# Computing each token tile with one expert: tokens sorted by expert on the chip

## The edit

A new function gives every pair of token and chosen expert a slot in a list sorted by expert, each expert's part beginning at a multiple of 128, and writes down which expert each tile of 128 slots belongs to. The token rows are scattered to a buffer in HBM by slot number, read back a tile at a time, turned, computed with the weights of that tile's expert (whose number is read into a register), written to HBM, and gathered again per token at the end, where the gate is applied. There are 23, 23 and 15 tiles in layers 1, 2 and 3, a count that is enough for any choice of the tokens; layer 1 also has 8 tiles for the shared expert. All eight experts' weights stay on the chip in split form. The loops over experts become straight code over tiles. An earlier stage fills the buffer with zeros. Cut to its core:

```diff
+TILES_MAX = 23
...
+def choose_slots(core, router, tiles, bias=None, experts=8, first=2, by_score=False):
...
+                pe.wait_ge(summed, 1)
+                pe.matmul(count_ps[:, 0:NT * E], upper[:, :], chosen[:, :, :], start=True, stop=False)
+                pe.matmul(count_ps[:, 0:NT * E], core.ones[:, :], sums[:, 0:NT, :], start=False, stop=True)
+                pe.matmul(count_ps[:, NT * E:(NT + 1) * E], core.ones[:, :], sums[:, NT, :], start=True,
+                          stop=True).then_inc(counted, 1)
...
+                chain(dve.tensor_reduce(rank[:, :, :], above[:, :, :, :], AX.X, ALU.add))
+                chain(dve.tensor_scalar(chosen[:, :, :], rank[:, :, :], float(first) - 0.5, None, ALU.is_lt))
...
+                chain(dve.tensor_copy(counts[:, :], count_ps[:, NT * E:(NT + 1) * E]))
+                chain(dve.tensor_tensor(reached[:, :, :], counts[:, :].unsqueeze(2).broadcast_to([P, E, E]),
+                                        steps[:, :].unsqueeze(1).broadcast_to([P, E, E]), ALU.is_gt))
+                chain(dve.tensor_reduce(filled[:, :], reached[:, :, :], AX.X, ALU.add))
+                chain(dve.tensor_tensor(reached[:, :, :], lower[:, :, :], filled[:, :].unsqueeze(1).broadcast_to([P, E, E]),
+                                        ALU.mult))
+                chain(dve.tensor_reduce(begin[:, :], reached[:, :, :], AX.X, ALU.add))
+                chain(dve.tensor_tensor(end[:, :], begin[:, :], filled[:, :], ALU.add))
+                chain(dve.tensor_tensor(passed[:, 0:tiles, :], order[:, 0:tiles].unsqueeze(2).broadcast_to([P, tiles, E]),
+                                        end[:, :].unsqueeze(1).broadcast_to([P, tiles, E]), ALU.is_ge))
+                chain(dve.tensor_reduce(expert[:, 0:tiles], passed[:, 0:tiles, :], AX.X, ALU.add))
+                chain(dve.tensor_scalar(core.tile_expert[:, 0:tiles], expert[0:1, 0:tiles], float(E - 1), None, ALU.min))
+                chain(dve.scalar_tensor_tensor(out=place[:, :, :], in0=over_tile(begin[:, :]), scalar=float(P),
+                                               in1=count_ps[:, 0:NT * E].rearrange("p (t e) -> p t e", t=NT),
+                                               op0=ALU.mult, op1=ALU.add))
+                for k in range(first):
+                    for what, out in ((place, slot), (prob, core.slot_gate)):
+                        chain(dve.scalar_tensor_tensor(out=picked[:, :, :], in0=rank[:, :, :], scalar=float(k),
+                                                       in1=what[:, :, :], op0=ALU.is_equal, op1=ALU.mult))
+                        chain(dve.tensor_reduce(out[:, :, k], picked[:, :, :], AX.X, ALU.add))
+                chain(dve.tensor_copy(core.slot_id[:, :, 0:first], slot[:, :, :]))
...
+def routed_feed_forward(core, up, down, hidden, tiles, func, first=2, paired=False, shared=False, up_bias=None,
+                        down_bias=None, gamma=None, add_norm=False):
...
+    n_dense = NT if shared else 0
+    N = n_dense + tiles
+    RING = 2
...
+    slices = [("up", c, part) for c in range(DC) for part in range(parts)] + [("down", g, 0) for g in range(NG)]
+    NS = len(slices)
+    sources = ([0] if shared else []) + [e + bool(shared) for e in range(E)]
+    homes = ([E - 1] if shared else []) + list(range(E))
+    NW = len(sources)
+    def weights_before(i):
+        if i < n_dense:
+            return 1
+        return bool(shared) + min(i - n_dense, E - 1) + 1
+    def weights_in(i):
+        if i < 0:
+            return [0, 1]
+        if shared and i + 2 >= NW - 1:
+            return [NW - 1] if i == NT else []
+        return [i + 2] if i + 2 < NW else []
...
+        w_up_high = s.sb("w_up_high", [P, E, DC, wide], F16)
+        w_up_low = s.sb("w_up_low", [P, E, DC, wide], F16)
+        w_down_high = s.sb("w_down_high", [P, E, NF, D], F16)
+        w_down_low = s.sb("w_down_low", [P, E, NF, D], F16)
...
+            @block.sync
+            def _(sp):
+                def load_weights(w):
+                    for j, sl in enumerate(slices):
+                        n = w * NS + j
+                        if n >= RING:
+                            sp.wait_ge(w_low_done, n - RING + 1)
+                        kind, k, part = sl
+                        for m, a, b in runs_of(sl):
+                            if kind == "up":
+                                src = d[up][sources[w], k * P:(k + 1) * P, part * hidden:(part + 1) * hidden]
+                                sp.dma_start(raw[0:m, n % RING, a:b], src).then_inc(raw_in[n % RING], 16)
+                            else:
+                                f0 = groups[k][0] + a // D
+                                src = d[down][sources[w], f0 * P:f0 * P + (b - a) // D * m, :]
+                                sp.dma_start(raw[0:m, n % RING, a:b].rearrange("p (f m) -> p f m", m=D),
+                                             src.rearrange("(f p) m -> p f m", p=m)).then_inc(raw_in[n % RING], 16)
+                def load_rows(i):
+                    r = i - n_dense
+                    sp.wait_ge(x_turned, r - 1)
+                    sp.dma_start(x_rows[:, r % 2, :], d["slots"][r * P:(r + 1) * P, :]).then_inc(x_in[r % 2], 16)
...
+                for i in range(-1, N):
+                    if i >= 0 and n_dense + 2 <= i + 2 < N:
+                        load_rows(i + 2)
+                    for w in weights_in(i):
...
+                        load_weights(w)
...
+            @block.gpsimd
+            def _(pool):
+                for t in range(NT):
+                    for k in range(first):
+                        pool.indirect_dma_start(
+                            out=d["slots"], out_offset=bass.IndirectOffsetOnAxis(ap=core.slot_id[:, t, k:k + 1], axis=0),
+                            in_=core.xn[:, t, :], in_offset=None).then_inc(scattered, 16)
+                pool.wait_ge(scattered, 16 * n_scattered)
+                for k in range(2):
+                    pool.dma_start(x_rows[:, k, :], d["slots"][k * P:(k + 1) * P, :]).then_inc(x_first[k], 16)
+                def low_parts(i):
+                    for g, group in enumerate(groups):
+                        pool.wait_ge(hid_done, NG * i + g + 1)
+                        if i >= 2:
+                            pool.wait_ge(out_done, i - 1)
+                        for m, f1, f2 in rows_of(group):
+                            full = hid[0:m, i % 2, f1:f2, :]
+                            done = pool.tensor_tensor(hid_low[0:m, i % 2, f1:f2, :], full, upper_half(m, i % 2, f1, f2),
+                                                      ALU.subtract)
+                        done.then_inc(hid_split, 1)
+                def keep_rows(r):
+                    pool.wait_ge(y_ready, r + 1)
+                    pool.dma_start(d["slot_out"][r * P:(r + 1) * P, :], y_rows[:, r % 2, :]).then_inc(y_kept[r % 2], 16)
+                for i in range(N):
+                    low_parts(i)
+                    if i - 1 >= n_dense:
+                        keep_rows(i - 1 - n_dense)
+                keep_rows(tiles - 1)
+                for r in range(2):
+                    pool.wait_ge(y_kept[r], 16 * ((tiles + 1 - r) // 2))
+                for t in range(NT):
+                    for k in range(first):
+                        pool.indirect_dma_start(
+                            out=got[k][:, t, :], out_offset=None, in_=d["slot_out"][0:tiles * P, :],
+                            in_offset=bass.IndirectOffsetOnAxis(ap=core.slot_id[:, t, k:k + 1], axis=0)).then_inc(gathered[t], 16)
...
+                def weight(buf, i, n, a, b, m=P):
+                    if i < n_dense:
+                        return buf[0:m, E - 1, n, a:b]
+                    return buf[0:m, bass.ds(which[i], 1), n, a:b].rearrange("p e f -> p (e f)")
+                def up_tile(i):
+                    pe.wait_ge(w_low_done, NS * weights_before(i))
+                    pe.wait_ge(x_split, i + 1)
+                    for g, group in enumerate(groups):
+                        banks = ([up_ps[2 * g], up_ps[2 * g + 1]] if paired else [up_ps[(NG * i + g) % 4]])
+                        if paired and i >= 1:
+                            pe.wait_ge(hid_done, NG * (i - 1) + g + 1)
+                        if not paired and NG * i + g >= 4:
+                            pe.wait_ge(hid_done, NG * i + g - 3)
+                        for part in range(parts):
+                            for f in group:
+                                a, w = pieces[f]
+                                a += part * hidden
+                                out = banks[part][0:w, (f - group[0]) * P:(f - group[0] + 1) * P]
+                                for c in range(DC):
+                                    high = weight(w_up_high, i, c, a, a + w)
+                                    low = weight(w_up_low, i, c, a, a + w)
+                                    pe.matmul(out, high, x_high[:, i % 2, c, :], start=(c == 0), stop=False)
```

(212 more changed lines are left out.)

237 lines of the change are left out of this document (231 added, 6 removed).

## The computation

```python
# layer 1: hidden 1024, 1 shared and 8 routed experts, K = 2, gelu
for i in range(E_SHARED):
    shared_out = shared_out + _expert(x, shared_up[i], shared_down[i])
probs = jax.nn.softmax(jnp.einsum('bsh,he->bse', x, router_w), axis=-1)
top_k_prob, top_k_idx = jax.lax.top_k(probs, K)
onehot = jax.nn.one_hot(top_k_idx, E_ROUTED, dtype=x.dtype)
gates = jnp.einsum('bsk,bske->bse', top_k_prob, onehot)
for e in range(E_ROUTED):
    y = _expert(x, routed_up[e], routed_down[e])
    routed_out = routed_out + gates[..., e:e + 1] * y
return shared_out + routed_out + x
# layer 2: hidden 704, value * silu(gate), 8 experts, 2 per token
h = jnp.einsum('bsd,ehd->bseh', xn, w_up)
val, gate = jnp.split(h, 2, axis=-1)
y = jnp.einsum('bseh,edh->bsed', val * jax.nn.silu(gate), w_down)
yk = jnp.take_along_axis(y, ids[..., None], axis=2)
return jnp.sum(yk * c[..., None], axis=2) + skip
# layer 3: hidden 1024, 8 experts, 1 per token, with biases
h = jax.nn.silu(jnp.einsum('btd,edh->bteh', x, W1) + b1)
o = jnp.einsum('bteh,ehd->bted', h, W2) + b2
return jnp.sum(o * top1_mask[..., None], axis=2) * top1_weight
```

## The kernel as it stood

| | before |
|---|---|
| time, median of 3 runs | 5388.11 us |
| profiled execution: its own time / its span | 5393.81 us / 5392.0 us |
| TensorE busy (share of the span) | 4669.1 us (87%) |
| VectorE / ScalarE / GpSimd busy | 3107.3 / 2477.0 / 2298.6 us |
| HBM read / written | 208.73 / 28.54 MB |
| instructions | 110240 |

### One profiled run, no edit

The page is one execution under the profiler, slowest core; times in us unless marked ns, Lnnn a source line. Parts: engine busy times, 40 slices in busy tenths (PEclk is TensorE's granted clock), DMA queues, the critical chain, the costliest instruction groups (busy, mean ns, idle before and its releaser), DMA issues. The chain is left out here.

```text
span 5392.0 us, 110240 instructions
## 1 busy us (share of the span) xinstructions
PE 4669.1 (87%) x43448; PEld 3242.6 (60%) x43448; DVE 3107.3 (58%) x6688; ACT 2477.0 (46%) x5391; POOL 2298.6 (43%) x2306
## 2 busy tenths in 40 slices
PE   5788888867999979699889999579979999987898
PEld 3466666764666658555556666345536666676565
DVE  4667765445666655344466666555556666654443
ACT  1566665113666642255356656222225666511554
POOL 1477776002666640133246666123316666600332
PEclk9899999768999976699989999689989999866899
DMA  1533331003334410111133443011013443200110
GB/s 49 160 116 121 123 120 62 6 5 84 99 100 111 107 36 0 43 39 47 45 87 101 114 111 90 12 49 48 32 53 107 108 106 102 56 11 3 55 47 31
DMA packets 238296, 376.95 MB, mean 70 GB/s; under 512 B 87696, under 2 KB 154616, under 8 KB 237626
## 3 DMA queue, kind: packets, MB, share of 16 engines
q1 hardware_dynamic: 237888, 371.31, 24.2%
HBM read 208.73 MB, written 28.54 MB: 44 GB/s over the span
## 5 line engine op out<-in xcount | busy, mean ns | idle before, releaser
L1834 DVE TENSOR_REDUCE cross_top_parts<-cross_score_ps 128x1 f32<-128x512 f32 (+3 forms) x1536 | 844.9, 570 | 512.4 <-PE cross_score_ps L1558 510.0
L1534 POOL TENSOR_TENSOR cross_probs_low<-cross_probs 128x512 f16<-128x512 f32 (+1 forms) x768 | 657.5, 880 | 962.1 <-ACT cross_probs L1760 961.8
L1534 POOL TENSOR_TENSOR cross_probs_low<-x_norm_t 128x512 f16<-128x512 f32 (+1 forms) x768 | 659.0, 880 | 340.2 <-ACT x_norm_t L1760 339.8
L2196 PE MATMUL ffn_up_ps<-ffn_xnt_high,ffn_w_up_high 128*128 128x512 f16 x992 | 389.9, 393 | 150.1 <-POOL ffn_w_up_low L2153 83.8
L2299 DVE TENSOR_TENSOR ffn_hid_low<-ffn_hid_piece,ffn_hid_high 128x512 f16<-128x512 f32 (+1 forms) x384 | 384.9, 1009 | 199.1 <-ACT ffn_hid_piece L2251 99.8
L1573 PE MATMUL cross_weight_ps<-cross_q_parts,cross_k_rows 98*128 98x128 f16 (+3 forms) x4992 | 469.6, 226 | 33.3 <-issue 12.5
L1558 PE MATMUL cross_score_ps<-cross_k_rows,cross_q_parts 33*128 33x512 f16 (+3 forms) x1280 | 436.8, 347 | 30.8 <-DVE cross_top_parts L1834 16.4
L1573 PEld LDWEIGHTS cross_weight_ps<-cross_q_parts,cross_k_rows 98*128 98x128 f16 (+3 forms) x4992 | 344.1, 101 | 175.9 <-issue 106.9
L2214 PE MATMUL ffn_out_ps<-ffn_w_down_high,ffn_hid_high 128*128 128x256 f16 (+1 forms) x1536 | 419.7, 273 | 8.2 <-DVE ffn_hid_low L2299 8.2
L2214 PE MATMUL ffn_out_ps<-ffn_w_down_low,ffn_hid_high 128*128 128x256 f16 (+1 forms) x1536 | 418.4, 272 | 0.0
L2214 PE MATMUL ffn_out_ps<-ffn_w_down_high,ffn_hid_low 128*128 128x256 f16 (+1 forms) x1536 | 418.4, 272 | 0.0
(11 more groups left out here) (307 smaller groups left out, 10829.7 us busy)
## 6 DMA issues: line engine op xcount, KB each, us to landing
cross_k_rows<-cross_k_high SPq DMA_DIRECT2D x768, 100.1 KB, 2.2
cross_k_rows<-cross_k_low SPq DMA_DIRECT2D x384, 100.1 KB, 2.2
cross_ctx_high<-kept_ctx_high SPq DMA_DIRECT2D x45, 800.5 KB
cross_ctx_low<-kept_ctx_low SPq DMA_DIRECT2D x45, 800.5 KB
x_res<-in_ctx SPq DMA_DIRECT2D x48, 512.0 KB, 4.1
cross_ctx<-in_ctx_t SPq DMA_DIRECT2D x15, 1601.0 KB, 7.6
kept_ctx_high<-cross_ctx_high SPq DMA_DIRECT2D x16, 800.5 KB, 10.7
kept_ctx_low<-cross_ctx_low SPq DMA_DIRECT2D x16, 800.5 KB, 11.9
```

What stands on the lines that cost most here:

```text
L1534: pool.tensor_tensor(probs_low[u % 2][0:m, t0:t0 + k, :], probs[u % 2][0:m, t0:t0 + k, :], upper_half(m, u % 2, t0, t0 + k), ALU.subtract) ...
L1834: dve.tensor_reduce(top_parts[:, u % 2, n:n + 1], score_ps[n % 2][:, 0:w], AX.X, ALU.max).then_inc(part_found, 1)
L2196: mm = pe.matmul(bank[0:w, :], wp[:, c, part * hidden + a:part * hidden + a + w], xp[:, c, h * BANK:(h + 1) * BANK], start=(c == 0 and j = ...
```

## A guess before measuring

TensorE was taken to bound the three expert stages; layer sums of 400, 372 and 225 us plus 36 for slot arithmetic gave 1,033 against 1,224 us, 190 less: 5,200 us, range 5,050 to 5,400.

## On the chip

Change in run time: -5.9%.

The changed kernel takes 5066.1 us (median of 4 runs, 5064.39 to 5067.16) against 5386.67 us for the kernel before beside it: a ratio of 0.9405 with a 95% interval of 0.9388 to 0.9421, so 321 us less. The profiled execution has a span of 5065.0 us.

A forecast was written before the change was run, and what follows sets the result against it.

The forecast's parts named there:

- The main cause: Expert stages of layers 1 to 3, bound by TensorE: token tiles cut from 72, 64 and 64 to 31, 23 and 15.
- the price of a tile: Expert stages: 7.7 us for a tile of layers 1 and 3, 9.4 us in layer 2, plus 2 us allowed.
- the fill of the slot buffer: Zeros written to the slot buffer in an earlier stage; the prediction gave this transfer no time.
- Weights: First tiles of each expert stage: 15 us per expert (18 in layer 2), six tiles at that pace.
- Slot arithmetic: Computing the slots for the three expert stages: 36 us added in all.
- Start: Before the first tile, two experts' weights arrive: 28, 30 and 28 us in layers 1, 2 and 3.
- Gather: Behind each layer's last tile, not hidden: 16 transfers at 2.2 us are 35 us; 40, 40 and 20 us summed.
- The scatter: Token rows to the slot buffer: 8 or 16 small transfers, hidden behind the arrival of the weights.
- The base: The three expert stages before the change, taken as 1,224 us together.
- The way to a slower kernel: Register-addressed products do not overlap, 0.226 us each: three stages some 1,470 us, kernel about 5,600 us; slower given 0.17.

## Looking back

### Why the prediction was right, and where it was not

The forecast was 5,200 us, 190 less than before, in a range of 5,050 to 5,400 us; the outcome is 5066.1 us, 321 less. The direction and its cause held. That the outcome lies inside the range is luck: two errors of opposite sign met. A tile was priced too high, and a transfer that fills a buffer was not priced at all. With that transfer made fast the kernel took 4984.75 us, below the range.

**The main cause.** The number of token tiles fell from 72, 64 and 64 to 31, 23 and 15, and TensorE set the pace of the expert stages before (busy 88 to 94% of their windows). After, it does so in 349 of the 828 us of the three expert parts, and the arrival of the weights paces another 295 us; the chain of waits shows that for layer 3, and in layers 1 and 2 ScalarE's waits for landings, 49 and 51 us, point to it. With layer 3 computing 64 tiles in the new form its stage took 582.4 us, against 237.4 us with 15 and 434.5 us before. So a tile costs 7.04 us, more than the 6 us that 128 tokens of one expert cost before (a window of 383 us for 64), and the whole gain of layer 3 is in the tiles that are not computed. For layers 1 and 2 this is an estimate from the same traces: 72 and 64 tiles at 7.0 and 8.8 us would take over 500 us each, more than their stages took before (467.8 and 459.1 us).

**The step that failed: the price of a tile.** The prediction took 0.1 us for an up product of 128 columns by dividing the busy time of a row of the cross attention by its count (469.6 us for 4,992 products), and so 7.7 us for a tile of layers 1 and 3 and 9.4 us for one of layer 2, and it allowed 2 us more for reading the expert's number and for hand-overs: 9.7 and 11.4 us. The trace after has 6.9 to 7.0 and 8.8 us. At full granted clock, with the expert a constant, an up product starts 0.056 us after the last one, about a quarter of the 0.22 us that a product of 512 columns took before. The products of the cross attention are that close too: in the trace before, eight of them take 0.62 us together.

```profile
1330.56 0.62 PE L1573 MATMUL cross_weight_ps<-cross_q_parts,cross_k_rows 98*128 98x128 f16 x8
```

That is seven gaps of 0.056 us and the full length of the last, 0.22 us. The 4,992 products stand in 1,012 such groups of 1 to 21, and the full length at the end of each is what raises the quotient to 0.094 us. Down products follow every 0.11 us, near the 0.12 us taken, and reading and using the expert's number cost 1.4 us a tile in layer 3 and 1.8 us in layer 2, near the 2 us allowed. By the prediction the tiles computed after the last weights have arrived cost 25 x 9.7 + 17 x 11.4 + 9 x 9.7 = 524 us; in the trace those windows last 149, 142 and 58 us, 349 together. Of these 174 us of gain not seen, some 114 are the price of a tile. The other 60 come from their number: about 45 tiles were left for those windows where the prediction had 51, as more than six tiles of each layer were computed while weights still arrived.

**The term that was left out: the fill of the slot buffer.** The prediction did not price the transfer that fills the buffer with zeros. It lengthened the stage of layer 0 that holds it from 43.0 to 129.1 us, since the stage waits for it and it ran at a DMA share of 0.06, one of 16 DMA engines' worth, at 26 GB/s, with its 23 tiles as the outermost dimension. With the dimension of 128 rows outermost it took 12.3 us and the kernel 4984.75 us, so 81 us of the change's gain were lost here. The Trainium skill, page DMA: Bandwidth & Descriptors, section "Why a DMA increments its semaphore by 16 and not by 1", says that the number of engines is the largest one up to 16 that divides the slowest dimension of both sides; 23 allows only one, 128 allows 16. The trace agrees, with a DMA share of 0.06 in the one order and 0.95 in the other.

**The terms that held.** Weights: forecast were 15 us for an expert (18 in layer 2) through a ring of two buffers that weights land in; the tiles that wait for them come every 12.5 us (16.3), and these windows last 105, 108 and 82 us where 90, 108 and 90 were forecast, though with about 10, 7 and 7 tiles in place of six each. Slot arithmetic: forecast 36 us; from the normalisation to the start of the expert part the three stages need 123 us in place of 92, 31 more. Start: 28, 30 and 28 us forecast up to the first tile; 28, 35 and 37 measured, as layer 3 first does the bias products, which take 7 us. Gather: 40, 40 and 20 us forecast with the end of the stage; 31, 30 and 24 measured, with a gather issued every 1.25 us. The scatter was hidden, as forecast.

**The base was read short.** The windows that the prediction took for the stages before add up to 1,224 us; from the first load of weights to the next stage they last 441, 422 and 406 us, 1,269 together. So 45 us of the expert parts before were left out of the base, while the parts after were forecast whole.

Together: 997 us were forecast for the three expert parts and 828 measured (313, 314 and 201), 169 less; 45 more from the base and 5 from the slot arithmetic; 86 back for the fill. That makes the 131 us between the forecast and the outcome, to within 2.

**The way to a slower kernel that the prediction named** was that products whose expert is read from a register would not overlap and would cost their single duration of 0.226 us. They do overlap: three of them take 0.24 us together. But the reading and the address arithmetic are not free: with constants in their place, which leaves out the choice of the expert, the kernel took 4995.31 us, 71 less than the changed kernel, and a tile of layer 3 5.5 us in place of 6.9.

### What to carry to other kernels

Sorting work by expert pays the old tiles at their old price, less the tiles that are left at the price of the new form, less what the sorting adds. The price of a tile is to be read from starts in a timeline of a dense stream, not from a busy sum divided by a count, nor from a single duration. Small lines of a diff that set something up, such as a fill, belong in the sum too: look at the outermost dimension of such a transfer and at who waits for it. When fewer products are left, the stage meets its next limits at once: here the arrival of the weights in the first tiles, and address arithmetic in TensorE's queue.

### What the runs showed of the hardware

Three down products in the changed kernel (TensorE's timeline, layer 3):

```profile
4989.14 0.27 PE L2723 MATMUL ffn_out_ps<-ffn_w_down_high,x_norm 128*128 x1
4989.25 0.27 PE L2724 MATMUL ffn_out_ps<-ffn_w_down_low,x_norm 128*128 x1
4989.36 0.27 PE L2725 MATMUL ffn_out_ps<-ffn_w_down_high,ffn_hid_low 128*128 x1
```

At full granted clock (1.00 in the stretch of these lines) products with a weight load of 128 columns each start every 0.11 us for 256 columns, and every 0.056 us for 128 in the run with constants; so the weight loads, 0.1 us each on their own, are hidden. In layer 3, where TensorE had waited 6.8 us for weights, the granted clock is 0.50, the level of 1.2 GHz, and the 48 up products of a tile start every 0.107 us; in a tile that did not wait it is 1.00, with the address instructions among the products:

```profile
core 0: us, PE busy (x) PEld busy (x) DVE busy (x) ACT busy (x) POOL busy (x), PEclk, DMA share, GB/s
4921.80:4927.00 5.20, 5.15 (x48) 4.99 (x49) 1.56 (x3) 2.70 (x5) 2.20 (x3) 0.50 0.50 161
4998.50:5002.50 4.00, 4.00 (x51) 3.08 (x50) 0.42 (x1) 0.05 (x1) 1.65 (x3) 1.00 0.25 67
```

So a tile that waited is often also computed more slowly: its 48 up products start within 5.1 us here, against 3.9 us.

The Trainium skill, page TensorE: Matmul & The Clock Gate, section "Back-to-back issue gap", has about 81 ns for a product of 128 columns in a stream of weight loads and products, and its formula for a single gap gives 55.8 ns. The stream in the run with constants has 0.056 us, so here the formula holds and not the 81 ns.

Two address instructions in a group of three products of 128 columns are enough to slow the group from 0.167 to about 0.24 us. There are exceptions in the changed kernel, such as twelve up products from 4991.76 us that still start every 0.056 us; that TensorE's queue had a lead there is likely, but not shown. In the down products of 256 columns, 0.11 us apart, two address instructions in a group of three do not show.

One transfer of 2,944 KB between places in HBM took 12.3 us (a DMA share of 0.95) or some 114 us (0.06; issued at 1195.8 us, the next stage starting at 1310.8 us) by the order of its dimensions alone.
